# Half-tile loads for the first two tile pairs, and a reordered last stage, in a local-attention kernel

### What does this kernel compute?

```python
q = (x @ WQ_w + WQ_b).reshape(Bx, Lx, nh, d)
k = (x @ WK_w + WK_b).reshape(Bx, Lx, nh, d)
ak = (ax @ WK_w + WK_b).reshape(Bx, 1, nh, d)
av = (ax @ WV_w + WV_b).reshape(Bx, 1, nh, d)
pad_k = jnp.pad(k, ((0, 0), (1, 1), (0, 0), (0, 0)))
k_shift = jnp.stack([pad_k[:, t:Lx + t] for t in range(3)], axis=3)
K = concatenate([akb, k_shift], axis=3)      # akb, avb: ak, av for every token
V = concatenate([avb, k_shift], axis=3)
scores = jnp.einsum('blhd,blhjd->blhj', q, K) / jnp.sqrt(jnp.float32(d))
alphas = jax.nn.softmax(scores, axis=-1)
att = jnp.einsum('blhj,blhjd->blhd', alphas, V).reshape(Bx, Lx, nh * d)
return x + att @ WO_w + WO_b
```

### Which lines change?

The first two tile pairs (c = 0 and 1 of keys and queries, h = 0) are each contracted in two pieces, all four first pieces before the second pieces. Their weights come as half tiles (columns 0 to 255, then 256 to 511), with semaphores, high parts and low parts of their own; the transfer order is one half of keys 0, the first part of x, the other three first halves, the second part of x, and the four second halves, with the biases behind them. VectorE makes the low parts of both query tiles, GpSimd those of the key tiles. In the last stage VectorE sums the taps of tile 0 too, `value_low` follows in a new order, and the last two channel tiles are done for row block t = 0 first and then for t = 1.

```diff
...
 WARM = 10
 WARM_BETWEEN = 2
 
+FIRST = 4
+
 
 
 
@@ -74,14 +76,18 @@
 SPLIT = [i for i in ITEMS if i[0] in "kqo"]
 
 
-DVE_LOW = [("q", 0)]
-POOL_LOW = [i for i in SPLIT if i not in DVE_LOW]
+
+DVE_LOW = [(("q", c), part) for part in range(2) for c in range(FIRST // 2)]
+POOL_LOW = [(("k", c), part) for part in range(2) for c in range(FIRST // 2)] + [(i, None) for i in SPLIT[FIRST:]]
+
+HIGH = [(i, part) for part in range(2) for i in SPLIT[:FIRST]] + [(i, None) for i in SPLIT[FIRST:]]
+PART_COLS = {0: slice(0, C // 2), 1: slice(C // 2, C), None: slice(0, C)}
 
 
 LAST_COLS = (slice(0, C // 2), slice(C // 2, C))
 
 
-DVE_SUMS = [(1, NC - 1)]
+DVE_SUMS = [(1, 0), (1, NC - 1)]
 
 
 def build(nc, xT, wts, cond_rows, bo_rows, biases_in, collect_in, spread_in, out):
@@ -163,6 +169,7 @@
         alpha = ps_s[:, 0:TAPS * HALF].rearrange("p (j n) -> p j n", j=TAPS)
 
         raw_in = [sem(f"raw_in{s}") for s in range(RING)]
+        half_in = [[sem(f"half_in{n}{part}") for part in range(2)] for n in range(FIRST)]
         x_in = [[sem(f"x_in{h}{n}") for n in range(2)] for h in range(2)]
         small_in = sem("small_in")
         cond_in = sem("cond_in")
@@ -213,19 +220,27 @@
                 return own_value_ready, DVE_SUMS.index((h, c)) + 1
             return pool_value_ready, POOL_SUMS.index((h, c)) + 1
 
-        def low_done(item):
-
-            if item in POOL_LOW:
-                return w_low_pool, POOL_LOW.index(item) + 1
-            return w_low_dve, DVE_LOW.index(item) + 1
+        def last_part(item):
+            return 1 if ORDER[item] < FIRST else None
+
+        def high_done(item, part=None):
+            return w_hi_ready, HIGH.index((item, part)) + 1
+
+        def low_done(item, part=None):
+            if (item, part) in POOL_LOW:
+                return w_low_pool, POOL_LOW.index((item, part)) + 1
+            return w_low_dve, DVE_LOW.index((item, part)) + 1
 
         def raw_slot(item):
             n = ORDER[item]
             return raw[:, n % RING, :]
 
-        def raw_arrived(item):
+        def raw_arrived(item, part=None):
             n = ORDER[item]
-            return raw_in[n % RING], 16 * (n // RING + 1)
+            if n < FIRST:
+                return half_in[n][part], 16
+
+            return raw_in[n % RING], 16 * (n // RING + (n % RING >= FIRST))
 
         def window(c, h):
 
@@ -251,24 +266,31 @@
                     if before[0] == "v":
                         sp.wait_ge(wv_used, before[1] + 1)
                     else:
-                        sp.wait_ge(*low_done(before))
+                        sp.wait_ge(*low_done(before, last_part(before)))
                 sp.dma_start(raw_slot(item), wts[item[0]][item[1]]).then_inc(raw_in[n % RING], 16)
 
             def load_x(h, n):
                 k = slice(n * KC // 2, (n + 1) * KC // 2)
                 sp.dma_start(x_raw[:, h, k, :], xT[h, :, k, :]).then_inc(x_in[h][n], 16)
 
-            load(("k", 0))
+            def load_half(item, part):
+                n, cols = ORDER[item], PART_COLS[part]
+                sp.dma_start(raw_slot(item)[:, cols], wts[item[0]][item[1]][:, cols]).then_inc(half_in[n][part], 16)
+
+            load_half(("k", 0), 0)
             load_x(0, 0)
-            load(("q", 0))
+            for item in ITEMS[1:FIRST]:
+                load_half(item, 0)
             load_x(0, 1)
+            for item in ITEMS[:FIRST]:
+                load_half(item, 1)
             sp.dma_start(biases[:], biases_in).then_inc(small_in, 16)
-            for item in ITEMS[2:]:
+            for item in ITEMS[FIRST:]:
                 load(item)
                 if item == ("q", NC - 1):
                     load_x(1, 0)
                     load_x(1, 1)
-                if item == ("q", 1):
+                if item == ("q", 2):
                     sp.dma_start(collect[:], collect_in).then_inc(collect_in_sb, 16)
                 if item == ("q", NC - 2):
                     sp.dma_start(cond[:], cond_rows).then_inc(cond_in, 16)
@@ -310,9 +332,10 @@
             def keys_of(h, c, ks=range(KC)):
                 n = SEQ[h, c]
                 before = []
-                if h == 0 and ks[0] == 0:
-                    pe.wait_ge(w_hi_ready, SPLIT.index(("k", c)) + 1)
-                    before.append(((1, 0, 0), *low_done(("k", c))))
+                if h == 0:
+                    part = None if len(ks) == KC else 2 * ks[0] // KC
+                    pe.wait_ge(*high_done(("k", c), part))
+                    before.append(((1, 0, ks[0]), *low_done(("k", c), part)))
                 if n == 0:
                     before += X_WAITS
                 if n >= 2:
...
@@ -385,10 +409,14 @@
             keys_of(0, 0, first)
             warm_up(WARM_BETWEEN)
             queries_of(0, 0, first)
+            keys_of(0, 1, first)
+            queries_of(0, 1, first)
             warm_up(WARM_BETWEEN)
             keys_of(0, 0, second)
             queries_of(0, 0, second)
-            for c in range(1, NC):
+            keys_of(0, 1, second)
+            queries_of(0, 1, second)
+            for c in range(FIRST // 2, NC):
                 keys_of(0, c)
                 if c == 4:
                     for cc in range(4):
@@ -422,18 +450,22 @@
 
             pe.wait_ge(k_ready, 2 * NC)
             fill = {1: NC - 2, 3: NC - 1}
-            for c in range(NC):
+            for c in range(NC - 2):
                 output_of(1, c, 0)
                 output_of(1, c, 1)
                 if c in fill:
                     output_of(0, fill[c], 1)
 
+            for t in range(2):
+                for c in range(NC - 2, NC):
+                    output_of(1, c, t)
+
         @block.scalar
         def _(act):
-            def weight_high(item):
-                w, c = item
-                act.wait_ge(*raw_arrived(item))
-                act.activation(w_hi[w][:, c, :], raw_slot(item), ACT.Copy).then_inc(w_hi_ready, 1)
+            def weight_high(item, part=None):
+                (w, c), cols = item, PART_COLS[part]
+                act.wait_ge(*raw_arrived(item, part))
+                act.activation(w_hi[w][:, c, cols], raw_slot(item)[:, cols], ACT.Copy).then_inc(w_hi_ready, 1)
 
             def x_high(h, n):
                 k = x_piece(h, n)
@@ -473,15 +505,16 @@
 
             act.wait_ge(warm_set, 2)
             act.activation(warm_exp, warm_exp, ACT.Exp)
-            weight_high(("k", 0))
-            ahead = iter(SPLIT[1:])
+            weight_high(("k", 0), 0)
             x_high(0, 0)
             x_high(0, 1)
-            weight_high(next(ahead))
+            for item in SPLIT[1:FIRST]:
+                weight_high(item, 0)
             x_high(0, 2)
             x_high(0, 3)
-            for _ in range(2):
-                weight_high(next(ahead))
+            for item in SPLIT[:FIRST]:
+                weight_high(item, 1)
+            ahead = iter(SPLIT[FIRST:])
             for c in range(NC):
                 keys_out(0, c)
                 if c < NC - 2:
@@ -518,10 +551,10 @@
                 ins.then_inc(dve_step, 1)
                 return steps[0]
 
-            def weight_low(item):
-                w, c = item
-                dve.wait_ge(w_hi_ready, SPLIT.index(item) + 1)
-                dve.tensor_tensor(w_lo[w][:, c, :], raw_slot(item), w_hi[w][:, c, :].bitcast(F32),
+            def weight_low(item, part):
+                (w, c), cols = item, PART_COLS[part]
+                dve.wait_ge(*high_done(item, part))
+                dve.tensor_tensor(w_lo[w][:, c, cols], raw_slot(item)[:, cols], w_hi[w][:, c, cols].bitcast(F32),
                                   ALU.subtract).then_inc(w_low_dve, 1)
 
             def x_low(h, n):
@@ -613,9 +646,12 @@
             lows = iter(DVE_LOW)
             x_low(0, 0)
             x_low(0, 1)
-            weight_low(next(lows))
+            for _ in range(FIRST // 2):
+                weight_low(*next(lows))
             x_low(0, 2)
             x_low(0, 3)
+            for _ in range(FIRST // 2):
+                weight_low(*next(lows))
             dve.wait_ge(small_in, 16)
             dve.tensor_scalar(neg_bk[:], bk, -1.0, None, ALU.mult).then_inc(neg_bk_ready, 1)
             for c in range(NC):
@@ -648,18 +684,17 @@
             logits_shifted(1)
             value_low(0, 7)
             softmax_weights(1)
-            for c in range(3):
+            value_terms(1, 0)
+            value_terms(1, 1)
+            own_value(1, 0)
+            value_terms(1, 2)
+            for c in range(3, NC):
+                value_low(1, c - 3)
                 value_terms(1, c)
-            value_low(1, 0)
-            value_terms(1, 3)
-            for c in range(4, NC):
-                value_terms(1, c)
-                value_low(1, c - 3)
             own_value(1, NC - 1)
-            value_low(1, NC - 3)
-            value_low(1, NC - 2)
+            for c in range(NC - 3, NC):
+                value_low(1, c)
             add_residual(0)
-            value_low(1, NC - 1)
```

(17 more changed lines are left out.)

### Where does the old version spend its time?

The page is one execution under the profiler, slowest core; times in us unless marked ns, Lnnn a source line. Parts: engine busy times, 40 slices in busy tenths (PEclk is TensorE's granted clock), DMA queues, the critical chain, the costliest instruction groups (busy, mean ns, idle before and its releaser), DMA issues.

```text
span 91.9 us, 1659 instructions; the slowest of 8 cores (90.5 to 91.9 us)
## 1 busy us (share of the span) xinstructions
PE 85.2 (93%) x638; PEld 73.7 (80%) x638; DVE 60.7 (66%) x97; ACT 34.9 (38%) x83; POOL 53.9 (59%) x58
## 2 busy tenths in 40 slices
PE   5999679999999999999999999999999996999950
PEld 4777569998899997799999799978688863877830
DVE  1045024144044999979985988998674989998860
ACT  6235198655719350049635212332410032224100
POOL 0040089999975500008789999999920597896000
PEclk9999999999999999999999999999999999999999
DMA  1789999599999996987781200000029910000146
GB/s 34 213 210 227 294 339 192 177 168 237 274 279 324 286 194 169 252 257 242 160 185 47 78 0 7 0 0 0 0 39 178 206 33 11 0 0 0 64 172 220
DMA packets 7592, 13.25 MB, mean 144 GB/s; under 512 B 1056, under 2 KB 1312, under 8 KB 7584
## 3 DMA queue, kind: packets, MB, share of 16 engines
q1 hardware_dynamic: 7056, 12.10, 49.7%
q0 software_dynamic: 528, 1.05, 6.6%
HBM read 12.10 MB, written 1.05 MB: 143 GB/s over the span
## 4 chain that ended last, share of the span: by engine, by line
PE 72%; DMA 9%; DVE 8%; POOL 3%; SPq 2%; ACT 1%; issue 1%; DVEq 1%; POOLq 0%
PE ps_q L294 24%; PE ps_k L294 21%; DMA raw<-in_wk 9%; PE ps_o L349 6%; PE ps_k L376 4%; PE ps_k L372 3%; PE ps_k L373 3%; PE ps_o L372 2%; DVE value_terms_apart L550 2%; PE ps_o L376 2%; PE ps_o L373 2%; DVE raw L570 2%; DVE wk_lo L562 2%; POOL wk_lo L673 1%; DVE x_raw L541 1%; DVE x_raw L550 1%
## 5 line engine op out<-in xcount | busy, mean ns | idle before, releaser
L673 POOL TENSOR_TENSOR wk_lo<-raw,wk_hi 128x512 fp32r<-128x512 f32 x8 | 10.3, 1293 | 11.7 <-ACT wk_hi L436 11.7
L673 POOL TENSOR_TENSOR wo_lo<-raw,wo_hi 128x512 fp32r<-128x512 f32 x8 | 10.6, 1341 | 10.6 <-ACT wo_hi L436 10.6
L680 POOL TENSOR_TENSOR pair_value<-value_terms_apart 128x256 f32<-128x256 f32 x12 | 9.6, 802 | 5.6 <-DVE value_terms_apart L550 5.5
L550 DVE SCALAR_TENSOR_TENSOR value_terms_apart<-keys,key_to_value,ps_s 128x768 f32<-128x768 f32 x12 | 11.9, 1004 | 1.3 <-PE ps_s L362 1.3
L294 PE MATMUL ps_k<-x_hi,wk_hi 128*128 128x258 f32 (+1 forms) x64 | 10.9, 291 | 1.2 <-ACT wk_hi L436 1.2
L460 ACT ACTIVATE keys<-ps_k,neg_cond_key 128x257 f32<-128x257 f32 (+1 forms) x16 | 7.6, 476 | 11.1 <-PE ps_k L294 11.0
L541 DVE SCALAR_TENSOR_TENSOR score_terms_apart<-ps_q,biases,keys 128x768 f32<-128x768 f32 x8 | 8.1, 1012 | 5.0 <-PE ps_q L294 5.0
L294 PE MATMUL ps_k<-x_lo,wk_hi 128*128 128x258 f32 (+1 forms) x64 | 11.0, 291 | 0.0
L294 PE MATMUL ps_q<-x_hi,wq_hi 128*128 128x256 f32 x64 | 10.9, 290 | 0.0
L294 PE MATMUL ps_k<-x_hi,wk_lo 128*128 128x258 f32 (+1 forms) x64 | 10.6, 286 | 0.1
L294 PEld LDWEIGHTS ps_k<-x_hi,wk_hi 128*128 128x128 f32 x64 | 9.1, 192 | 1.9 <-ACT wk_hi L436 1.4
(11 more groups left out here) (75 smaller groups left out, 156.7 us busy)
## 6 DMA issues: line engine op xcount, KB each, us to landing
raw<-in_wk SPq DMA_DIRECT2D x8, 256.0 KB, 6.8
raw<-in_wq SPq DMA_DIRECT2D x8, 256.0 KB, 6.7
raw<-in_wv SPq DMA_DIRECT2D x8, 256.0 KB, 7.0
raw<-in_wo SPq DMA_DIRECT2D x8, 256.0 KB, 5.3
x_raw<-in_xT SPq DMA_DIRECT2D x4, 258.0 KB, 6.1
raw<-in_x SPq DMA_DIRECT2D x4, 256.0 KB, 3.4
raw<-in_bo POOLq DMA_DIRECT2D x1, 1024.0 KB, 9.2
out<-raw SPq DMA_DIRECT2D x3, 256.0 KB, 2.1
```

The source lines that it names most:

```text
L550: dve.scalar_tensor_tensor(value_term[n % V_SLOTS], window(c, h), key_to_value[:, c:c + 1], alpha, ALU.add, ALU.mult).then_inc(value_term_ ...
L673: pool.tensor_tensor(w_lo[w][:, c, :], raw_slot(item), w_hi[w][:, c, :].bitcast(F32), ALU.subtract).then_inc(w_low_pool, 1)
L680: pool.tensor_tensor(pair_value[:, n % PAIRS, :], own[:, 0, :], own[:, 1, :], ALU.add).then_inc(pair_ready, 1)
```

### How fast was the old version?

| what | value |
|---|---|
| median of 3 runs (lowest to highest) | 93.31 us (93.18 to 93.77) |
| profiled execution, its own time | 93.7 us |
| span of its slowest core (core 6; all cores 90.5 to 91.9) | 91.9 us |
| TensorE matmul busy | 85.2 us (93%) |
| VectorE busy | 60.7 us (66%) |
| GpSimd busy | 53.9 us (59%) |
| ScalarE busy | 34.9 us (38%) |
| granted TensorE clock, all cores | 0.999 to 1.0 |
| chain that ended last, by engine | TensorE 72%, DMA 9%, VectorE 8%, GpSimd 3% |

### What did the forecast say?

TensorE was taken to bound the kernel, its chain nearly all matmuls from 10.4 to 71 us. 93.31 - 0.9 (start) - 1.0 (end) = 91.4 us, 8 times in 10 between 90.0 and 92.8 us.

### Did it help?

Run time went up by 1.2%.

| | before | changed |
|---|---|---|
| median | 93.25 us (93.04 to 93.77, 4 runs) | 94.50 us (94.32 to 94.83, 4 runs) |
| ratio of the changed kernel to the one before | | 1.0125 (95% interval 1.008 to 1.017) |
| spans of the cores in the profiled execution | 90.5 to 91.9 us | 92.0 to 92.8 us |

The kernel became 1.25 us slower. The page after, of core 2, the slowest: its span, the busy time of the engines, and the shares of the chain that ended last.

The account below looks back on a forecast made before the run.

Parts of the forecast that it names:

- a gain of 0.9 us at the start: Start: TensorE resumes near 10.8 to 11.0 us instead of 10.39 us with 1.43 us more work done; net about 0.9 us.
- The arrival of x: Start: second part of x, issued two transfers later (about 1 us of issuing), still arrives near 9.9 us.
- The idle time of 1.62 us: Start: TensorE idles 1.62 us before the second part of x is used at 9.92 us; two more pieces fit there.
- The added pieces: Start: a pair of pieces, 12 matmuls or 1.43 us of the chain, is done by TensorE when x arrives.
- Everything after it is bound by TensorE, so it carries through: After the start: TensorE bounds all that follows, so the net gain of about 0.9 us reaches the kernel's time.
- The gain at the end: Last stage: one sum moved to VectorE, GpSimd finishes about 0.8 us sooner; about 1.0 us gained.
- replay of the queues: Last stage: replaying the engines' queues puts the last matmul near 87.6 us instead of 88.67 us.
- The strongest way to the other side: Second halves near 13 us cost TensorE about 1.7 us, end gain eaten: 94.8 us; slower had chance 0.07.
- VectorE's extra reduction: Last stage: one more reduction (1.0 us) on VectorE; in the opposing case it delays the low parts and eats the gain.

Follow-up runs that it names:

- the swap on ScalarE: Changed kernel with ScalarE making the high part of value tile 4 before taking the last keys out of PSUM: 93.86 us, ratio 1.0044.

### Why the last stage gave nothing

The same two instructions meet in every round of the last stage. Timeline of core 7 with the last stage alone changed:

```profile
76.29 0.92 POOL L683 TENSOR_TENSOR pair_value<-x_raw 128x256 f32<-128x256 f32 x1
...
77.46 0.47 DVE L566 SCALAR_TENSOR_TENSOR wk_lo<-value,cond_value_biased,wk_hi 128x256 fp32r<-128x256 f32 x1
77.68 0.85 POOL L690 TENSOR_TENSOR value<-pair_value,x_raw 128x256 f32<-128x256 f32 x1 [0.48 <-POOL pair_value L683]
```

And of core 2 with the whole change:

```profile
77.75 0.92 POOL L715 TENSOR_TENSOR pair_value<-x_raw 128x256 f32<-128x256 f32 x1
...
78.81 0.74 POOL L722 TENSOR_TENSOR value<-pair_value,x_raw 128x256 f32<-128x256 f32 x1
78.92 0.91 DVE L595 SCALAR_TENSOR_TENSOR wk_lo<-value,cond_value_biased,wk_hi 128x256 fp32r<-128x256 f32 x1
```

With the old start GpSimd stands idle for 0.48 us ahead of the addition for tile 3, elsewhere 0.14 us. That lets VectorE begin first, and the rounds that follow take 1.66 us. With the new start the gap is not there, GpSimd begins first, and the rounds take 1.76 us. All eight cores of each kernel do the same. In the kernel before, the same gap is ahead of the addition for tile 2, which is the third addition of the stage there, as tile 3's is here. With the start alone changed the gap is gone too, and there that is a gain: the old last stage takes 17.87 us and not 18.2 us. Of the two orders, only the new one profits from the gap.

**Addition delayed**: the changed kernel, with the gap put back by a wait.

```diff
                 pool.wait_ge(pair_ready, n + 1)
+                if (h, c) == (1, 3):
+                    pool.wait_ge(value_term_ready, SEQ[1, 4] + 1)
```

> The changed kernel with one wait more: in the last stage GpSimd's addition for tile 3 also waits for VectorE's product of tile 4, which delays it by about 0.3 us, as it is delayed on all eight cores in the kernel with the new last stage alone, so that VectorE's low part begins first. Theory (who begins first decides which of the two is slowed, and that holds for the rounds that follow): the low parts from tile 2 on take 0.48 us instead of 0.91 us, a round 1.66 us instead of 1.76 us, the distance from the second group of spreading matmuls to the end of the last matmul falls from 18.23 us to 17.7 us, and the kernel takes 93.8 to 94.2 us. Rival (VectorE's own work bounds the last stage, a delay of GpSimd can only lengthen it): 18.2 to 18.6 us and 94.4 to 94.8 us.

Measured: the distance fell to 17.7 us on all eight cores (17.65 to 17.70), as expected. Timeline of core 2:

```profile
78.85 0.47 DVE L595 SCALAR_TENSOR_TENSOR wk_lo<-value,cond_value_biased,wk_hi 128x256 fp32r<-128x256 f32 x1
79.09 0.83 POOL L724 TENSOR_TENSOR value<-pair_value,x_raw 128x256 f32<-128x256 f32 x1 [0.50 <-DVE value_terms_apart L583]
```

The kernel's time was 94.33 us, ratio 1.0139 (1.0082 to 1.0197), outside the expected 93.8 to 94.2 us and no better than the changed kernel's ratio of 1.0125. The shorter stage is seen in the cores and not in the slowest of them: over the four executions the cores' spans have a median of 91.7 us, in the changed kernel 92.2 us. In the profiled execution the slowest core began late (its score terms h=0, c=7 end at 37.88 us, the median at 37.3 us). So the 0.5 us is shown for the stage, and not for the kernel's time.

### The late start

The end of the score terms h=0, c=7, by which the start is judged here, varies from one execution to the next: kernels that share the changed start up to there have medians of 37.07 to 37.33 us, the two with the old start 35.87 and 36.41 us. A difference of 0.2 us between two executions shows nothing.

**ScalarE's order**: the keys of tile 0 leave PSUM ahead of the second half of queries 1, and VectorE negates the key bias one low part earlier (the same kind of move, not shown).

```diff
-            for item in SPLIT[:FIRST]:
+            for item in SPLIT[:FIRST - 1]:
                 weight_high(item, 1)
             ahead = iter(SPLIT[FIRST:])
             for c in range(NC):
                 keys_out(0, c)
+                if c == 0:
+                    weight_high(SPLIT[FIRST - 1], 1)
```

> The changed kernel with two instructions moved: ScalarE takes the keys of tile 0 out of PSUM before it converts the second half of queries 1, and VectorE negates the key bias one low part earlier. Theory (the start loses because ScalarE works in order behind the half tile that lands last, at 12.95 us, so that the weights of keys 2 are converted at 14.46 us and TensorE waits 0.70 us and later 0.15 us for them and their low part): they are converted near 13.5 us, TensorE goes on without a gap, the second score terms end 1.0 us earlier or more, and the kernel takes 93.0 to 93.8 us. Rival (the halves land too late, whatever the order; TensorE is bound by the transfers until 16.5 us): within 0.3 us of the changed kernel, 94.2 to 94.7 us.

Measured: 94.70 us, ratio 1.015 (1.0102 to 1.0198): nothing gained, my theory fell. The score terms h=0, c=7 end at 37.14 us at the median. Timeline of core 6:

```profile
13.82 0.17 DVE L657 TENSOR_SCALAR neg_bk<-biases 128x8 f32<-128x8 f32 x1 [1.79 <-DMA biases<-in_biases]
...
15.01 0.50 PE L316 MATMUL ps_q<-x_hi,wq_hi 128*128 128x256 f32 x2 [1.20 <-ACT wq_hi L468]
```

Behind ScalarE's order lay another wait: the biases, now queued behind ten transfers.

**Biases early**: that kernel with the biases ahead of the four second halves.

```diff
+            sp.dma_start(biases[:], biases_in).then_inc(small_in, 16)
             for item in ITEMS[:FIRST]:
                 load_half(item, 1)
-            sp.dma_start(biases[:], biases_in).then_inc(small_in, 16)
```

> The kernel of the run before it (keys of tile 0 taken before the half of queries 1, key bias negated one low part earlier; 94.70 us), with the transfer of the biases put back behind the second part of x, ahead of the four second halves. Theory (the 12 KB of biases, queued behind the second halves, land at 13.8 us and hold VectorE for 1.79 us and ScalarE for 1.51 us; with them the weights of keys 2 and TensorE): the bias is negated before 12 us, the second score terms end before 16.0 us (17.0 us at the median with the biases late), those of c = 7 near 36.0 us (37.1 us), and the kernel takes 93.3 to 94.0 us. Rival (the half tiles themselves come too late, the biases are a bystander): score terms of c = 7 within 0.3 us of 37.1 us and the kernel within 0.3 us of 94.7 us.

Measured: 94.33 us, ratio 1.0145 (1.0095 to 1.0194); the score terms h=0, c=7 end at 36.98 us at the median, 37.14 us with the biases late. The theory fell: the bias is negated at 12.34 us at the median, not before 12 us. The rival's bound on the score terms holds; the kernel's time lies 0.37 us below 94.70 us, just outside its 0.3 us, but the ratios to the kernel before are the same (1.0145 and 1.015). Timeline of core 7, its slowest:

```profile
11.04 0.73 ACT L475 ACTIVATE x_hi<-x_raw 128x258 fp32r<-128x258 f32 x2 [1.81 <-DMA x_raw<-in_xT]
```

On this core ScalarE waited 1.81 us for the second part of x. With the wait for the biases gone, the next transfer is what counts.

**Whole tiles**: the changed kernel, its order of computing kept, with the four weight tiles transferred whole, one semaphore for each (`load_whole` and its semaphores are not shown).

```diff
...
-            load_half(("k", 0), 0)
+            load_whole(("k", 0))
             load_x(0, 0)
             for item in ITEMS[1:FIRST]:
-                load_half(item, 0)
+                load_whole(item)
             load_x(0, 1)
-            for item in ITEMS[:FIRST]:
-                load_half(item, 1)
```

> The changed kernel with the four first weight tiles transferred whole again, in the order keys 0, first part of x, queries 0, keys 1, queries 1, second part of x, biases: six transfers in place of ten for the same bytes; the order of computing, the halves on ScalarE, VectorE and GpSimd stay as changed. Theory (the loss at the start is in the transfers: SyncE issues a half tile of 128 KB in the 0.47 us that a whole tile of 256 KB takes, and the first 9 us carry 144 GB/s at the mean of the cores instead of 176 GB/s): 165 GB/s or more in the first 9 us, the second part of x is used before 9.4 us (9.6 us at the median in the changed kernel), the last of the four weight tiles is converted before 11.5 us (12.5 us), the score terms of c = 7 end near 36.3 us (37.3 us), and the kernel takes 93.3 to 94.0 us, with the tie between VectorE and GpSimd and the last stage as in the changed kernel. Rival (the new order of computing with its halves costs the time, whatever the transfers): score terms of c = 7 within 0.3 us of 37.3 us and the kernel 94.2 to 94.8 us.

Measured: 94.28 us, ratio 1.0074 (1.0035 to 1.0113). The first 9 us carried 190 GB/s at the mean of the cores (176 before, 144 changed), and the score terms h=0, c=7 end at 36.79 us, 0.54 us sooner than in the changed kernel, 0.38 us later than before. But the second part of x was used at 10.13 us, not before 9.4 us, and the last of the four weight tiles was converted at 11.68 us, not before 11.5 us. The kernel's time missed the theory's range and lies in the rival's; the score terms lie 0.54 us from 37.3 us, outside the rival's 0.3 us. Busy time in the first 9 us of core 0, before, changed and with whole tiles (the columns are PE, PEld, DVE, ACT, POOL, granted clock, DMA share, GB/s):

```profile
0.00:9.00 9.00, 7.47 (x27) 5.55 (x27) 1.97 (x7) 3.99 (x8) 1.48 (x5) 1.00 0.70 180
```
```profile
0.00:9.00 9.00, 7.40 (x30) 5.71 (x30) 1.65 (x7) 3.88 (x8) 1.67 (x6) 1.00 0.68 151
```
```profile
0.00:9.00 9.00, 7.50 (x27) 6.20 (x28) 1.64 (x6) 3.47 (x7) 1.30 (x6) 1.00 0.71 186
```

Transferring whole tiles brings the bytes back and 0.3 to 0.5 us of the lost start, measured from the earliest of the kernels with the changed start (37.07 us) or from the changed kernel. The rest may come from x, which still stands behind two more tiles; that isn't shown, as x in its old place was not tried.

**The three together**: whole tiles, the swap on ScalarE and the delayed addition.

> The changed kernel with three of the edits together: weight tiles transferred whole, the high part of value tile 4 ahead of the last keys on ScalarE, and the addition for tile 3 of the last stage waiting for VectorE's product of tile 4. Theory (the three losses are separate and add up: about 0.64 us at the tie before the last score terms, 0.53 us in the last stage, 0.2 to 0.5 us of the start): last score terms 4.0 to 4.2 us after those before them, 17.7 us from the second group of spreading matmuls to the end of the last matmul, and 92.8 to 93.3 us. Rival (what is saved on GpSimd and VectorE at the two ties is lost again before the output lands): 93.6 to 94.2 us, no better than the swap on ScalarE alone (93.86 us).

This run gave no comparison: the granted clock was 0.92 to 0.97 on all cores, for this kernel (96.64 us) as for the one before (96.36 us).

> The same kernel with the three edits together, on another occasion, as the granted clock was 0.94 to 0.97 on all cores, the time of the kernel before 96.36 us, in the run before. Theory (the three losses are separate and add up): last score terms 4.0 to 4.2 us after those before them, 17.7 us from the second group of spreading matmuls to the end of the last matmul, and 92.8 to 93.3 us. Rival (what is saved at the two ties is lost again before the output lands): 93.6 to 94.2 us.

Here cores 0 to 3 ran at a granted clock of 0.88 to 0.92, so the kernel's time (97.64 us, the one before 97.31 us) answers nothing either; cores 4 to 7 ran at 0.98 to 1.0. Their spans at a clock of 0.99 or more (35 in nine executions) have a median of 90.8 us; such spans have a median of 92.2 us in the changed kernel (32 spans) and of 90.8 us before (127; 91.35 us for the 8 of this occasion). On cores 4 to 7 the last score terms come 3.92 us after those before them, and the last stage takes 17.7 us. So both losses of 0.5 us and more are gone together. By the spans the three edits recover 1.4 us on such cores, as much as the slowdown; but the numbers come from different occasions, and these cores ran beside four slowed ones, so for the kernel's time this isn't shown.

### Why was the prediction wrong?

The forecast was 91.4 us, a gain of 0.9 us at the start and 1.0 us at the end; the kernel took 94.5 us, 1.25 us more than before. The main cause is the new start: with the start changed alone the kernel took 94.46 us, with the last stage changed alone 92.56 us. About half of the slowdown is work at the start that waits for later transfers, and the other half a clash of VectorE and GpSimd far behind it, which the new start brings on. These steps of the prediction failed:

- **The arrival of x was read from one core.** The prediction let the second part of x arrive near 9.9 us, as on one core of the profiled execution. That core was the exception: there it was used at 9.92 us, on the seven others at 8.06 to 8.89 us (median of eight 8.38 us). Changed, it is the sixth transfer and not the fourth, issued at 3.06 us and not 2.11 us, and it is used at 9.12 to 10.01 us (median 9.63 us). The idle time of 1.62 us that two more pieces of work were to fill was there on that core only; on core 4, just as slow, x was used at 8.06 us and TensorE waited 1.16 us for weights.
- **The added pieces were taken to run without a gap.** (Each of the first two tile pairs is contracted in two pieces, as x comes in two parts; all first pieces go ahead.) TensorE did begin the second pieces at 10.77 us on the slowest core, as forecast (10.8 to 11.0 us). But before that the first of the added pieces had waited 1.09 us for its own half tile (four of eight cores waited so, 0.47 us or more), the last half tile was converted at 12.95 us, and TensorE then waited 0.70 us for the third pair's weights. SyncE needs 0.47 us to issue 128 KB as it does for 256 KB, and the first 9 us carried 144 GB/s at the mean of the cores, before 176 GB/s. Instead of a gain of 0.9 us the median core was 0.92 us late at the last score terms (VectorE's products of queries and keys) of the first half. With whole tiles in the same order of computing the first 9 us carried 190 GB/s and 0.54 us of that came back (0.3 us against the earliest of four kernels with the changed start, as executions differ). Moving only ScalarE's order, or that and the transfer of the biases, changed that point by 0.2 and 0.35 us, hardly more than executions of one start differ, and left the kernel at 94.70 and 94.33 us.
- **"Everything after it is bound by TensorE, so it carries through" failed.** The lag shrank to 0.7 us and then jumped to 1.4 us at the last score terms of the second half, in VectorE and GpSimd, which the change doesn't touch there. VectorE's low part of a value tile (the remainder behind its high part) takes 0.48 us alone and 1.06 us when an addition on GpSimd wins the clash. With the old start VectorE begins 0.09 to 0.12 us ahead and wins on all cores, with the new one 0.04 to 0.05 us ahead, and seven of eight cores lost 0.68 us. Giving VectorE back a lead of 0.2 us, by a swap of two instructions on ScalarE, took the kernel from 94.50 to 93.86 us. So about 0.65 us of the slowdown is this clash, and the late start itself the rest.
- **The gain at the end was mis-sized, and it was lost.** With the last stage changed alone the kernel gained 0.7 us (ratio 0.9931) and the stage shortened from 18.2 to 17.67 us, against a forecast of 1.0 us. How the prediction's replay of the queues priced a low part isn't on record; in rounds in which GpSimd begins first it takes 0.91 us and not 0.48 us, and in the kernel before five of the eight low parts of the stage already took 0.88 to 1.02 us. Which of the two begins first hung on an idle gap of 0.48 us on GpSimd ahead of one addition, which is there on all cores with the old start and on none with the new one. With the new start the stage takes 18.22 us. With that addition held back by a wait it took 17.7 us again on all eight cores, though the kernel, at 94.33 us, was hardly faster.

The Trainium skill has the clash as a rule: "SBUF — State Buffer", section "Who interferes with whom", says that a VectorE instruction with two SBUF inputs contends with a GpSimd instruction that reads SBUF, and that issue order decides who blocks. The traces agree on the order where one engine leads clearly (0.47 us for VectorE with a lead of 0.22 us, 0.91 us when GpSimd leads by 0.11 us). With a lead of 0.04 us they don't: VectorE begins first in the records and is the one stretched, to 1.06 us. Had the prediction priced the low parts by the rule, it would have asked who begins first in each round.

The strongest way to the other side that the prediction named, second halves landing near 13 us with the gain at the end eaten, at 94.8 us, was close to what happened, and slower had a chance of 0.07. The reason for the lost gain was another: the prediction blamed VectorE's extra reduction, but with the last stage changed alone, that reduction included, the kernel gained.

Not settled: what makes the gap of GpSimd. In the kernels that have it, a transfer on the queue of kind "instruction" appears 0.6 to 0.9 us after GpSimd goes on; the changed kernel has such a transfer in the same stretch but no gap there, and one GpSimd instruction more ahead of it. That was seen, not isolated. Nor was it isolated what in the new start shrinks VectorE's lead at the clash (it isn't how late a core is: a core of the new start that was early lost too), or tried whether x in its old place among the transfers gives back the rest of the start.

### What carries over to other kernels?

Before a wait is filled with other work, read its length on all cores, not only on the slowest, and ask whether the transfer that ends it keeps its place in the queue. Where VectorE and GpSimd share a stage, a shift of less than 0.1 us can change who wins and so every round after it: price their instructions at the contended length, and look for places where the two begin within about 0.1 us. A change of two parts should be timed part by part: here one part alone gained 0.7 us and lost it to the other.

### What did the runs show that was not expected?

- A clash of VectorE and GpSimd has two outcomes that last: rounds of 1.66 us when VectorE begins first, and of 1.76 us when GpSimd does. One more wait on GpSimd shortened its stage by 0.5 us.
- A lead of a few hundredths of a microsecond isn't a toss. In the six kernels with the new start and without the swap, over 48 cores, VectorE won on the 6 cores with a lead of 0.048 to 0.056 us in the records (0.48 us for its instruction) and lost on the 42 with 0.035 to 0.049 us (1.04 to 1.06 us).
- A transfer of 12 KB (the biases), issued at 5.44 us behind ten others, held VectorE until 13.82 us on one core of the kernel with ScalarE's order changed, 1.79 us of it idle.
